# Sixteen-head banded attention: the mask joins the scores as a matrix product, probabilities are divided before they are turned, and the values stay stationary

### What does this kernel compute?

```python
q = _rmsnorm(_rope(q), q_norm_w)          # 16 heads of 64
k = _rmsnorm(_rope(k), k_norm_w)          # 1 head of 64
mask = (cols <= rows) & (rows - cols <= WINDOW)      # WINDOW = 128
scores = jnp.einsum('bqgtd,bqgsd->bqgts', q, k) * scale
scores = jnp.where(mask[None, None, None], scores, NEG)
attn = jax.nn.softmax(scores, axis=-1)
out = jnp.einsum('bqgts,bqgsd->bqgtd', attn, v)
return out.transpose(...).reshape(Bx, Tx, 1024) @ wo.T
```

### What does the change do?

The mask is a bf16 constant (`band_b`) that an identity product puts into PSUM, and the scores accumulate on it. The maximum and the exponentials read PSUM. VectorE divides the rows of probabilities by their sums in SBUF, and TensorE turns them afterwards. For the values the 128x64 tile of values is the stationary operand and the turned probabilities move; the two heads fill the two halves of the output partitions, so the result comes out with features on partitions, is copied once, and goes into the output product as it is. The score products of the next step follow the wait for the exponentials rather than that for the bias. The output product of the first tile of sequence 0 begins before the last step's values. The other attentions keep the old code without the mask branch.

```diff
+            def banded(count):                                   # TensorE
+                def scores(s, c):
+                    for e in range(2):
+                        mm(bank(c, e)[:, 0:3 * P], ident_b[:], band_b[:], start=True, stop=False)
+                    for t in TILES:
+                        at, wd = (0, P) if t == 0 else (P, T)
+                        for e in range(2):
+                            r = slice(D * e, D * e + D)
+                            last = mm(bank(c, e)[:, at:at + wd], qT[c][r, s, t * P:(t + 1) * P], kT[c][r, e, 0:wd],
+                                      start=False, stop=(t == 1))
+                    last.then_inc(at_scores, 1)
+                def probs_turned(s, c):
+                    pe.wait_ge(l1_divided, nth(s, c))
+                    for x in range(6):
+                        if x == 4 and s > 0:
+                            pe.wait_ge(at_out, nth(s - 1, c))
+                        last = turn(ps[:, 4 * c + 2 + x // 4, (x % 4) * P:(x % 4 + 1) * P],
+                                    pr[c][:, x * P:(x + 1) * P])
+                    last.then_inc(at_turned, 1)
+                def values(s, c):
+                    pe.wait_ge(at_probsT, nth(s, c))
+                    for kt_ in TILES:
+                        for e in range(2):
+                            x = 3 * e + 2 * kt_
+                            last = mm(bank(c, 3)[D * e:D * e + D, T + kt_ * P:2 * T], vv[c][:, kt_, :],
+                                      prT[c][:, x * P:(x + 2 - kt_) * P], start=(kt_ == 0), stop=(kt_ == 1))
+                    last.then_inc(at_av, 1)
+                def rows_out(c, steps, t):
+                    for s in steps:
+                        last = mm(bank(c, 0)[:, 3 * P + t * D:3 * P + (t + 1) * D], aoT[c][:, s, t * P:(t + 1) * P],
+                                  w("L1_wo")[:, s * D:(s + 1) * D], start=(s == 0), stop=(s == count - 1))
+                    return last
+                for c in CH:
+                    pe.wait_ge(qT_ready, nth(1, c))
+                    scores(0, c)
+                for u in range(2 * count):
+                    s, c = u // 2, u % 2
+                    if s + 1 < count:
+                        pe.wait_ge(at_probs, nth(s, c))
+                        scores(s + 1, c)
+                    probs_turned(s, c)
+                    if u > 0:
+                        values((u - 1) // 2, (u - 1) % 2)
+                pe.wait_ge(at_out, nth(count - 2, 0))
+                rows_out(0, range(count - 1), 0)
+                values(count - 1, 1)
+                for c in CH:
+                    pe.wait_ge(at_out, nth(count - 1, c))
+                    if c == 0:
+                        rows_out(c, range(count - 1, count), 0)
+                    else:
+                        rows_out(c, range(count), 0)
+                    rows_out(c, range(count), 1).then_inc(ao_rows, 1)
...
-                for t in TILES:
-                    for c in CH:
-                        pe.wait_ge(at_out, nth(STEP["L1"] + 7, c))
...
-                        for hp in range(8):
-                            last = turn(ps[:, 4 * c + hp // 4, (hp % 4) * P:(hp % 4 + 1) * P],
-                                        att[c][:, t, hp * P:(hp + 1) * P])
...
+            def banded(count):                                   # ScalarE
...
+                            last = a(pr[c][:, 3 * P * e + at:3 * P * e + at + wd], bank(c, e)[:, at:at + wd], ACT.Exp,
...
+                    if u > 0:
+                        copy_turned((u - 1) // 2, (u - 1) % 2)
...
+                def banded(count):                               # VectorE
...
+                    def divide(s, c):
+                        dve.wait_ge(at_probs, nth(s, c))
+                        last[c] = done(v.reciprocal(rr[c][:, 0:4], rs[c][:, s % 2]))
+                        after(last[c])
+                        for e in range(2):
+                            for t, (at, wd) in enumerate(((0, P), (P, T))):
+                                x = pr[c][:, 3 * P * e + at:3 * P * e + at + wd]
+                                q = v.tensor_scalar(x, x, rr[c][:, 2 * t + e:2 * t + e + 1], None, ALU.mult)
+                        q.then_inc(l1_divided, 1)
+                    def keep_values(s, c):
+                        dve.wait_ge(at_av, nth(s, c))
+                        v.tensor_copy(aoT[c][:, s, :], bank(c, 3)[:, T:2 * T]).then_inc(at_out, 1)
+                    for c in CH:
+                        bias(0, c)
+                    for u in range(2 * count):
+                        s, c = u // 2, u % 2
+                        divide(s, c)
+                        if s + 1 < count:
+                            bias(s + 1, c)
+                        if u > 0:
+                            keep_values((u - 1) // 2, (u - 1) % 2)
+                    keep_values(count - 1, 1)
```

More of the change, by code:

```diff
@@ L88, in build @@
         maskb = sb("maskb", [P, P], BF16)
+        band_b = sb("band_b", [P, 3 * P], BF16)
         tri_b = sb("tri_b", [P, P], BF16)
@@ L180, in build @@
         z1 = [att[c][:, :, 0:544] for c in CH]
-        masked_s = [[zb[0][c][:].rearrange("p a b -> p (a b)")[:, 0:2 * P].rearrange("p (e x) -> p e x", e=2),
-                     zb[1][c][:].rearrange("p a b -> p (a b)").rearrange("p (e x) -> p e x", e=2)] for c in CH]
+        aoT = [att[c][:].rearrange("p t (a q) -> p (t a) q", q=T) for c in CH]
         kz = [qT[c][:, 0:4, :] for c in CH]
@@ L231, in build @@
             sem("at_" + n) for n in ("scores", "bias", "probs", "turned", "probsT", "av", "out")]
+        l1_divided = sem("l1_probs_divided")
         q_proj, q_used, q_sq, q_var, scales_ready, q_roped, q_turned, qT_ready = [
             sem("l1_" + n) for n in ("q_proj", "q_used", "sq", "var", "scales", "roped", "turned", "qT")]
-        ao_turned, ao_ready, ao_rows = [sem("l1_out_" + n) for n in ("turned", "ready", "rows")]
+        ao_rows = sem("rows_added")
         f1_z, f1_turned, f1_zT = [sem("f1_" + n) for n in ("z", "turned", "zT")]
@@ L484, in attention @@
                     s, c = u // 2, u % 2
[L485 to L488, removed]
                     pe.wait_ge(at_probs, nth(first + s, c))
@@ L491, in attention @@
                         if x == 4 or x + 1 == heads * len(bl) < 5:
-                            if s + 1 < count and not early_scores:
+                            if s + 1 < count:
                                 scores(s + 1, c)
@@ L619, in _ @@
                     turn_q(1, c)
[L620 to L623, removed]
-                for t in TILES:
-                    for c in CH:
-                        pe.wait_ge(at_out, nth(STEP["L1"] + 7, c))
-                        if t == 1:
-                            pe.wait_ge(ao_ready, nth(0, c))
-                        for hp in range(8):
-                            last = turn(ps[:, 4 * c + hp // 4, (hp % 4) * P:(hp % 4 + 1) * P],
-                                        att[c][:, t, hp * P:(hp + 1) * P])
[L632 to L639, removed]
+                banded(8)
                 features("L1_ffn_in", xn, rest=3, busy=7)
@@ L804, in logits_exp, with copy_turned, attention @@
                     a(prob[c][:, :, 0:width], prob[c][:, :, 0:width], ACT.Exp).then_inc(expd, 1)
-            def attention(first, count, heads, full, scale, masked=False):
+            def banded(count):
+                def copy_turned(s, c):
+                    act.wait_ge(at_turned, nth(s, c))
+                    a(prT[c][:], ps[:, 4 * c + 2:4 * c + 4, :].rearrange("p a b -> p (a b)")[:, 0:6 * P],
+                      ACT.Copy).then_inc(at_probsT, 1)
+                for u in range(2 * count):
+                    s, c = u // 2, u % 2
+                    act.wait_ge(at_bias, nth(s, c))
+                    for e in range(2):
+                        for t in TILES:
+                            at, wd = (0, P) if t == 0 else (P, T)
+                            last = a(pr[c][:, 3 * P * e + at:3 * P * e + at + wd], bank(c, e)[:, at:at + wd], ACT.Exp,
+                                     bias=nb[c][:, 2 * t + e:2 * t + e + 1],
+                                     scale=exs[c][:, t, 2 * s + e:2 * s + e + 1],
+                                     accum_out=rs[c][:, s % 2, 2 * t + e:2 * t + e + 1])
+                    last.then_inc(at_probs, 1)
+                    if u > 0:
+                        copy_turned((u - 1) // 2, (u - 1) % 2)
+                copy_turned(count - 1, 1)
+            def attention(first, count, heads, full, scale):
                 nb_ = len(blocks(full))
@@ L822, in attention @@
                             x = e * nb_ * P + at
-                            src = masked_s[c][t][:, e, :] if masked else bank(c, e)[:, at:at + wd]
-                            last = a(pr[c][:, x:x + wd], src, ACT.Exp,
+                            last = a(pr[c][:, x:x + wd], bank(c, e)[:, at:at + wd], ACT.Exp,
```

(48 more changed lines are left out.)

### Where does the old version spend its time?

How to read it: one execution, slowest core, us unless ns; L and a number is a source line. 1 busy time by engine, 2 the same in 40 slices (tenths; PEclk the granted TensorE clock), 3 DMA queues, 4 the chain that set the end, 5 groups by cost and what they waited for, 6 DMA issues and landing times.

```text
span 1466.3 us, 23049 instructions
## 1 busy us (share of the span) xinstructions
PE 1269.3 (87%) x8745; PEld 1019.9 (70%) x8745; DVE 830.9 (57%) x2968; ACT 540.4 (37%) x1427; POOL 162.1 (11%) x159
## 2 busy tenths in 40 slices
PE   3789879998989879989898978999898987999988
PEld 2568658767777748866776856876767865876776
DVE  5866597344536588344354669544462659833544
ACT  0003369212422449321441428620442336921143
POOL 1000150001000050000000033000100015000100
PEclk9889899998899979988798999988889988997879
DMA  6000000000000000000000000000000000000000
GB/s 177 1 1 1 1 1 1 1 1 1 1 2 1 2 0 1 2 1 0 1 1 2 2 1 1 1 0 1 1 1 3 1 1 1 1 1 1 0 1 15
DMA packets 3619, 8.59 MB, mean 6 GB/s; under 512 B 2658, under 2 KB 2979, under 8 KB 3180
## 3 DMA queue, kind: packets, MB, share of 16 engines
q1 hardware_dynamic: 3500, 7.02, 1.8%
HBM read 6.50 MB, written 0.52 MB: 5 GB/s over the span
## 4 chain that ended last, share of the span: by engine, by line
PE 65%; DVE 25%; issue 4%; ACT 3%; POOL 2%; DMA 1%; DVEq 0%; SPq 0%; POOLq 0%
PE ps L360 50%; PE ps L364 15%; DVE sm L1499 2%; POOL rstd L317 2%; ACT pr L824 2%; DVE qT L1503 1%; DVE att L1503 1%; DVE mx L1179 1%; DVE att L1292 1%; DVE qT L987 1%; DMA pack_early<-in_early 1%; DVE parts L1072 1%; DVE kk L1311 1%; DVE qT L985 1%; DVE sm L1293 1%
## 5 line engine op out<-in xcount | busy, mean ns | idle before, releaser
L360 PE MATMUL ps<-pack_early 128*128 128x128 f32 x1440 | 214.7, 318 | 19.9 <-issue 14.6
L360 PEld LDWEIGHTS ps<-pack_early 128*128 128x128 f32 x1440 | 207.7, 232 | 25.3 <-issue 22.1
L317 POOL TENSOR_TENSOR rstd<-st,half 128x2 f32<-128x2 f32 x96 | 68.8, 733 | 1150.8 <-DVE st L1079 1004.3
L360 PE MATMUL ps<-pack_late,xT 128*128 128x340 f32 (+6 forms) x608 | 168.7, 429 | 8.7 <-DVE sm L1294 3.4
L360 PEld LDWEIGHTS ps<-pack_late,xT 128*128 128x128 f32 (+1 forms) x608 | 106.3, 212 | 66.2 <-issue 22.3
L799 ACT ACTIVATE xT<-ps 64x256 f32<-64x256 f32 (+1 forms) x80 | 29.1, 378 | 328.0 <-PE ps L364 327.6
L824 ACT ACTIVATE pr<-zb,nb,exs 128x128 f32<-128x128 f32 (+1 forms) x256 | 137.7, 547 | 13.0 <-DVE nb L1185 12.6
L360 PE MATMUL ps<-vv,prT 128*128 128x64 f32 x880 | 117.8, 290 | 0.0
L360 PEld LDWEIGHTS ps<-vv,prT 128*128 128x128 f32 x880 | 115.3, 210 | 0.7 <-ACT prT L813 0.3
L364 PE MATMUL ps<-pack_early,pr 128*128 128x128 f32 x536 | 89.7, 300 | 21.3 <-ACT pr L824 19.1
L1267 DVE TENSOR_TENSOR zb<-xn,prob 128x512 f32<-128x512 f32 x128 | 81.5, 689 | 33.5 <-PE ps L364 33.1
(11 more groups left out here) (275 smaller groups left out, 2056.9 us busy)
## 6 DMA issues: line engine op xcount, KB each, us to landing
pack_late<-in_late SPq DMA_DIRECT2D x1, 2752.0 KB
pack_late<-in_late SPq DMA_DIRECT2D x1, 1116.5 KB
pack_early<-in_early SPq DMA_DIRECT2D x1, 704.5 KB
pack_early<-in_early SPq DMA_DIRECT2D x1, 544.0 KB
att<-in_ids SPq DMA_DIRECT2D x1, 512.0 KB
tower_out<-pack_early SPq DMA_DIRECT2D x1, 512.0 KB, 3.9
vecs<-in_vecs SPq DMA_DIRECT2D x1, 224.0 KB
pack_late<-in_late SPq DMA_DIRECT2D x1, 186.9 KB
```

The source lines that it names most:

```text
L317: nc.gpsimd.tensor_tensor(rstd[c][:, 0:2], st[c][:, 2, 0:2], half[:, 0:1].to_broadcast([P, 2]), ALU.pow).then_inc(rstd_ready, 1)
L360: return nc.tensor.matmul(o, l, r, start=start, stop=stop, **k)
```

### How fast was the old version?

| what | us |
|---|---|
| median of three runs (lowest to highest) | 1474.29 (1472.58 to 1475.81) |
| the profiled execution's own time | 1468.32 |
| its span | 1466.3 |
| TensorE busy in the span | 1269.3 (87%) |
| VectorE busy | 830.9 (57%) |
| ScalarE busy | 540.4 (37%) |
| attention steps of pass 1, 206.9 to 251.0: ScalarE, TensorE, VectorE busy | 44.04, 41.90, 39.50 of 44.10 |
| mean exponential 128x128 from SBUF, from PSUM | 0.495, 0.367 |

### Did it help?

Slower: a run takes 0.93% more time than it did.

The kernel became slower: 1487.59 us (median of four runs, 1486.08 to 1489.26) against 1473.67 before (the median of four runs as well), a ratio of 1.0093 with a 95% interval of 1.0075 to 1.011. That is 13.9 us.

A forecast was written before the change was run, and what follows sets the result against it. The prediction took the loop through VectorE and TensorE, 3.15 us a step, as the bound. Steps cost about 4 us a pass, end and start save about 5 and 1; net 1.5, times four 6 off 1474.3: 1468 us, 1448 to 1490.

The forecast's parts named there:

- the sum of the ring: Loop of division, turns, values and copy between VectorE and TensorE in the rewritten stage: estimated 3.15 us a step.
- The estimate for the values: TensorE's value products in a step: 0.7 us for 768 columns, 0.75 in the loop with their latency.
- The 0.65 for the turns: TensorE's turning of the divided probabilities, as part of the loop in each step: 0.65 us.
- The prediction's way to a loss: Multiplications 0.4 us each, loop 3.6; each pass loses 10, gains 6; kernel 1490 us. Slower in general got 0.40.
- The step before the change: One step, two heads of one sequence, in the old stage: 2.95 us, the distance of two score groups.
- 0.2 to 0.3 us more a step: Lengthening of each of fifteen steps by the loop, costing about 4 us a pass.
- the end of the stage: 32 turns and their copies go, 7 of 32 output products move earlier: about 5 us a pass saved.
- The microsecond expected at the start: Shorter way to the first exponential of the stage: 1 us a pass saved.
- the mask products: Two products added to TensorE's work in each step: estimated at 0.3 us.
- the engines' work: Work a step after the change: TensorE about 2.5 us, ScalarE under 2.8, VectorE without mask additions of 1.02.
- the 2.5 that was estimated for it: TensorE's need in each step of the rewritten stage after the change: about 2.5 us.
- the 0.1 us that was estimated: ScalarE's exponentials, reading PSUM after the change: 0.1 us less for each record.

### Why was the prediction wrong?

**The main cause.** Dividing the probabilities before they are turned closes a ring: VectorE divides step u, TensorE turns it and then makes the values of step u-1, VectorE copies those, and VectorE's program has that copy ahead of the division of u+1. The ring takes 3.33 us a step, where the kernel before needed 2.87, and this made the rewritten stage 8.3 us longer over the four passes although its end became shorter. With that copy alone moved one step later in VectorE's program, and all work kept, the step fell to 2.89 us and the kernel from 1487.6 to 1451.8, below the 1473.7 of the kernel before. With half a microsecond of other VectorE work taken out instead, the step stayed at 3.33 us and VectorE's wait grew by the same half.

Here the Trainium skill's page "PSUM — Partial Sum Buffer", section "Engine vs sequencer instructions", calls VectorE's queue strictly first in, first out. The traces agree: in the change as made the division of u+1 starts only behind a copy that waits 0.65 us for TensorE, though the exponentials that it needs had ended 1.7 us before.

**The step of the prediction that failed: the sum of the ring.** The prediction named the ring and its members, and put it at 3.15 us: 1.15 for the division, 0.65 for the turns, 0.75 for the values, 0.4 for the copy, 0.2 for hand-overs. Measured from start to start: copy 0.34, reciprocal 0.21, multiplications and hand-over 1.06, turns 0.81, values until the next copy 0.92, together 3.34. The turns were taken 0.16 too short and the values, whose 0.75 was to hold their latency, 0.17; the copy and the division with its hand-overs came 0.14 below their terms. The estimate for the values went back to a misread row: sixteen records of the lattice stage, whose products have the same form, are eight products, that is 1024 columns in 1.09 us, so that 768 columns come to 0.82 and not to the 0.7 that was taken. Measured, the values' products took 0.80 from start to start. The 0.65 for the turns names no row; in the trace before, six turns took 0.87, or 0.71 from start to start.

The prediction's way to a loss, 1490 us, lies close to the measured 1487.6, but that is luck: it had the four multiplications at 0.4 us each and a ring of 3.6, while they took 1.01 together and the ring 3.34, and the rest of the loss lies outside the stage.

The Trainium skill's page "TensorE: Matmul & The Clock Gate", section "Single matmul latency", gives the latency of a single bf16 product as a fixed time added to that of its columns. The products here are float32, and the trace agrees in kind: TensorE's next products start 0.80 us behind the first value product, but the copy that needs the last one starts after 0.92.

**The step before the change was taken too long.** The prediction used 2.95 us from one pair of score groups; the copies of turned blocks were 2.87 apart on average. Both errors have one sign: 0.2 to 0.3 us more a step were forecast, about 0.46 came. In pass 1 the steps cost 7.7 us where 4 were forecast. With that, the pass lost 2.8 us in the stage where a gain of 1.5 was forecast; 3.7 of these 4.3 us are the steps'.

**Right: the end of the stage.** About 5 us a pass were to be saved by the output products that need no turns and copies any more; 4.8 were. The microsecond expected at the start did not come: the first exponential comes 3.08 us behind the last group of scale factors, against 3.20. Its mask additions are gone, but the maximum now waits 1.91 us for the mask products and scores, which run at the lower clock there (0.50 until 206 us, eight score records in 1.65 us in place of 0.93). Stage for stage the four passes give 267.6 us against 259.3, that is 8.3 us of loss where 6 of gain were forecast.

**Not in the prediction: the clock outside the stage.** The prediction put the other stages at nothing. If the stage is as long in the timed runs as in the profiled ones, about 5.6 of the 13.9 us lie in code that was not changed. There TensorE runs the same products at other granted clocks. L3's experts took 57.2 to 57.9 us at 0.91 to 0.94 in the first three passes of the kernel before and 60.0 to 60.4 at 0.86 after. L2's experts took 35.2, 37.7, 39.4 and 39.7 us before and 39.4 to 39.6 in all four passes after, but of this only the first pass was a loss, since the second paid its short one back in L3's second attention. Filling TensorE's waits in the new stage with products that nothing reads left the kernel at 1486.2 us, so these waits alone are not the reason. What decides which variant a pass draws was not settled: the kernel before with a pause of 2.2 us a pass took 1501.5 us, far more than the pause, but it also made TensorE wait 3.24 us in place of 0.98.

**Right in kind: the engines' work.** All three engines had less to do, and with the copy moved one step later the stage took 59.4 to 60.0 us a pass against 64.1 to 66.0. TensorE then sets the step at 2.89 us, not at the 2.5 that was estimated for it: the mask products cost 0.43 from start to start rather than 0.3, and turns and values 0.80 each. The exponentials gained less than the 0.1 us that was estimated from PSUM records of 0.367 in other attentions: one of 128x128 fell from 0.495 to 0.459 on average. The records at 0.367 read no scale from SBUF, while L1's do; whether that is the difference was not tested.

### What carries over to other kernels?

When a division, a copy or a scaling moves ahead of a matrix product, write down the closed way through the engines' program orders, from an instruction back to its own successor one step later, and add it up from start to start with the wait for the last product in it: that sum bounds the step, whatever the busy shares say (here 3.34 us, where the busiest engine had 2.89 us of work). If it is longer than the busiest engine's work, first look for an instruction on it whose result is needed late, and let it run one step later.

### What did the runs show of the hardware?

A pause of 2.2 us a pass on VectorE cost the kernel before 28 us in all, 19 more than its own length: TensorE came out of a wait of 3.24 us at the lower clock (0.50 from 273 to 277 us), the next stage's clock was 0.78 in place of 0.94, and it took 2.1 us longer with the same work. In one and the same program the same 187 records took 35.2 us in one pass and 39.7 in another, so a difference of a few microseconds in a stage that nobody touched is no evidence about the change until its granted clock is compared. Nor is one stage enough: in each of the seven passes traced in which L2's experts took 37.4 to 37.8 us rather than 39.4 to 39.8, L3's second attention, two stages on, took 32.8 to 32.9 rather than 30.7.
